# Four fused graph layers with norms: norm roots in VectorE steps, weight residues in nine pieces, last gates by halves

## What was changed

Only the two first norms still take their power on GpSimd, which now computes their shift too. All other norms compute the inverse root on VectorE, by an integer seed and two polynomials, in eight short stages that depend on each other, with the variance and some intermediate values in PSUM; the first graph's last norm is done for all four tiles at once. The weights come in the same three loads but are split in nine pieces; five of them, 1924 columns, have their low parts made by VectorE straight from the unscaled weights, four pieces of the convolution's taps by GpSimd, and the tap sums come in two halves with their low parts on VectorE. The second graph's last gates are multiplied by halves of the nodes in six banks. The lists of all five engines, the order of the loads among them, are new. In the diff the lists of the loads, of GpSimd, and the parts of VectorE's and TensorE's that the text speaks of are shown.

```diff
+BY_POWER = (0,)
+RSQRT_SEED = 1597463007.0
...
+ROOT_A1, ROOT_B1, ROOT_A2, ROOT_B2, ROOT = -0.90348227, 1.7067572, -4.24197631, 5.26529555, 13.31228798
...
-PIECES = [("gin1", "conv1"), ("msg", "hh"), ("conv2", "conv2")]
+LOADS = (("gin1", "conv1"), ("msg", "hh"), ("conv2", "conv2"))
+TAP = {k: WCOLS["conv2"][0] + k * C for k in (0, 5, 9, 13, 17)}
+PIECES = (("gin1",) + WCOLS["gin1"] + (0,), ("gin2", WCOLS["gin2"][0], WCOLS["conv1"][1], 0),
+          ("msg", WCOLS["msg"][0], WCOLS["se"][1], 1),
+          ("conv2", TAP[0], TAP[5], 2), ("conv2", TAP[5], TAP[9], 2), ("conv2", TAP[9], TAP[13], 2),
+          ("conv2", TAP[13], TAP[17], 2),
+          ("ih", WCOLS["ih_conv"][0], WCOLS["ih_nmp"][1], 1), ("hh",) + WCOLS["hh"] + (1,))
+BY_VECTOR = (0, 1, 2, 7, 8)
+TAP_HALF = TAPS // 2 * C // 2
...
-            b.rstd, b.shift, b.root = ([own(f"{n}{k}", [P, T]) for k in range(4)]
-                                       for n in ("rstd", "shift", "root"))
+            b.rstd, b.shift, b.root, b.minus_mean, b.guess, b.power = (
+                [own(f"{n}{k}", [P, T]) for k in range(4)]
+                for n in ("rstd", "shift", "root", "minus_mean", "guess", "power"))
+            small = [b.bank[k][:, N - 32:] for k in (0, 1, 1, 0)]
+            b.root_psum = [m[:, 0:4 * T] for m in small]
+            b.mean_var = [b.mean_var[k][:] if k in BY_POWER else
+                          m[:, 4 * T:6 * T].rearrange("p (t q) -> p t q", t=T) for k, m in enumerate(small)]
...
-            bank = (graph[0].bank[2], graph[0].bank[3], graph[g].bank[3], graph[g].bank[2])[t]
-            return bank[:, N - P:]
+            bank = (graph[g].bank[1], graph[g].bank[2], graph[0].bank[2], graph[0].bank[3])[t]
+            return bank[:, 0:P]
+        RESET, UPDATE, INPUT = range(3)
+        def gate_bank(g, gate, half):
+            first, last = graph[0].bank, graph[1].bank
+            if g < GRAPHS - 1:
+                return (first[1], first[0], first[2])[gate]
+            return ((last[1], first[2]), (last[0], last[3]), (last[2], first[3]))[gate][half]
...
-                (at_load, 0, 0), (x_load, 0), (edges_load, 0), (edges_load, 1), (consts_load,), (at_load, 0, 1),
-                (at_load, 0, 2), (at_load, 0, 3), (w_rel_load,), (w_gcn_load,), (x_load, 1), (at_load, 1, 0),
-                (rel_b_load,), (a_load, 0), (at_load, 1, 1), (bias_rows_load,), (w_back_load, 0), (a_load, 1),
+                (at_load, 0, 0), (consts_load,), (edges_load, 0), (edges_load, 1), (x_load, 0), (at_load, 0, 1),
+                (at_load, 0, 2), (at_load, 0, 3), (x_load, 1), (w_rel_load,), (at_load, 1, 0), (at_load, 1, 1),
+                (w_gcn_load,), (rel_b_load,), (bias_rows_load,), (a_load, 0), (w_back_load, 0), (a_load, 1),
                 (w_back_load, 1), (w_back_load, 2), (store, 0, 0), (store, 0, 1), (store, 1, 0), (store, 1, 1)])
             sp.wait_ge(s["stored"], 2 * 16 * GRAPHS)
...
-            def norm_root(g, k, some=range(T)):
-                b, t = graph[g], slice(some[0], some[-1] + 1)
-                pool.wait_ge(s[VAR_DONE[k]], norms_before(g, k, some) + 1)
+            def norm_power(g, k, half=None):
+                b, t = graph[g], norm_tiles(half)
+                pool.wait_ge(s[VAR_DONE[k]], norms_before(g, k, half) + 1)
                 pool.wait_ge(s["memsets_done"], MEMSETS)
                 step(p.tensor_scalar(b.root[k][:, t], b.mean_var[k][:, t, 1], LN_EPS * NORM_SCALE[k] ** 2,
                                      1.0 / NORM_GAIN[k] ** 2, ALU.add, ALU.mult))
+                step(p.tensor_scalar(b.minus_mean[k][:, t], b.mean_var[k][:, t, 0], -1.0, None, ALU.mult))
+                pool.wait_ge(pool_step, steps[0] - 1)
+                step(p.tensor_tensor(b.rstd[k][:, t], b.root[k][:, t], minus_half[:, t], ALU.pow))
                 stepped()
-                p.tensor_tensor(b.rstd[k][:, t], b.root[k][:, t], minus_half[:, t], ALU.pow)\
-                    .then_inc(s[ROOT_DONE[k]], 1)
-            def root_last(g, half):
-                norm_root(g, 3, range(HT * half, HT * (half + 1)))
+                p.tensor_tensor(b.shift[k][:, t], b.minus_mean[k][:, t], b.rstd[k][:, t], ALU.mult)\
+                    .then_inc(s[NORM_DONE[k]], 1)
             def x_and_bias(g):
                 if g == GRAPHS - 1:
                 nc.gpsimd.tensor_tensor(graph[g].x_bias, graph[g].x_in, rel_b, ALU.add).then_inc(s["x_bias_done"], 1)
             def weights_lo(piece):
-                a, b = WCOLS[PIECES[piece][0]][0], WCOLS[PIECES[piece][1]][1]
-                pool.wait_ge(s["w_back_scaled"], piece + 1)
+                a, b = PIECES[piece][1:3]
+                pool.wait_ge(s["w_back_scaled"], done_before(piece, False) + 1)
                 lo_part(w_lo[:, a:b], w_raw[:, a:b], w_hi[:, a:b]).then_inc(s["w_back_lo_done"], 1)
-            def sums_of_taps():
+            def sums_of_taps(half):
                 a, b = WCOLS["conv2"]
-                taps = w_raw[:, a + C:b].rearrange("p (j e c) -> p j e c", e=2, c=C)
-                pool.wait_ge(s["w_back_scaled"], len(PIECES))
-                nc.gpsimd.tensor_tensor(tap_sums[:].rearrange("p (j c) -> p j c", c=C), taps[:, :, 1], taps[:, :, 0],
+                taps = w_raw[:, a + C:b].rearrange("p (j e c) -> p j e c", e=2, c=C)[:, 4 * half:4 * half + 4]
+                pool.wait_ge(w_back_loaded[2], 16)
+                pool.wait_ge(s["w_back_scaled"], len(PIECES) - len(BY_VECTOR))
...
-                (constants,), (idents,), (vectors,), (x_scaled_last,), (gcn_fold,), (x_lo_last,), (gin_diagonal,),
-                (x_and_bias, 0), (norm_root, 0, 0), (w_gcn_lo,), (weights_lo, 0), (x_and_bias, 1), (norm_root, 1, 0),
-                (norm_root, 0, 1), (weights_lo, 1), (sums_of_taps,), (weights_lo, 2), (hidden_lo_first, 0),
-                (norm_root, 1, 1), (tap_sums_lo,), (norm_root, 0, 2), (hidden_lo_first, 1), (features, 0),
-                (h1_lo, 0), (h1_sum, 0), (h1_sum_lo, 0), (norm_root, 1, 2), (x3T_and_shift, 0), (features, 1),
-                (kernel_lo, 0, 0), (h1_lo, 1), (h1_sum, 1), (kernel_lo, 0, 1), (kernel_lo, 0, 2), (kernel_lo, 0, 3),
-                (x3T_and_shift, 1), (kernel_lo, 1, 0), (h1_sum_lo, 1), (kernel_lo, 1, 1), (kernel_lo, 1, 2),
-                (kernel_lo, 1, 3), (root_last, 0, 0), (root_last, 0, 1), (root_last, 1, 0), (root_last, 1, 1)])
+                (constants,), (idents,), (vectors,), (x_scaled_last,), (x_lo_last,), (gcn_fold,), (x_and_bias, 0),
+                (w_gcn_lo,), (weights_lo, 3), (weights_lo, 4), (x_and_bias, 1), (norm_power, 0, 0),
+                (norm_power, 1, 0), (sums_of_taps, 0), (gin_diagonal,), (weights_lo, 5), (sums_of_taps, 1),
+                (hidden_lo_first, 0), (hidden_lo_first, 1), (weights_lo, 6), (h1_sum, 0), (h1_lo, 0), (features, 0),
+                (h1_sum_lo, 0), (features, 1), (kernel_lo, 0, 0), (x3T_and_shift, 0), (h1_lo, 1), (h1_sum, 1),
+                (kernel_lo, 0, 1), (h1_sum_lo, 1), (x3T_and_shift, 1), (kernel_lo, 0, 2), (kernel_lo, 0, 3),
+                (kernel_lo, 1, 0), (kernel_lo, 1, 1), (kernel_lo, 1, 2), (kernel_lo, 1, 3)])
...
+            def w_back_lo(piece):
+                a, b = PIECES[piece][1:3]
+                dve.wait_ge(s["w_back_hi_done"], piece + 1)
+                lo_from(w_lo[:, a:b], w_raw[:, a:b], w_hi[:, a:b], SW).then_inc(s["w_vector_lo_done"], 1)
+            def tap_sums_lo(half):
+                dve.wait_ge(s["tap_hi_done"], half + 1)
+                lo_from(tap_part(w_lo, half), tap_sums[:, half * TAP_HALF:(half + 1) * TAP_HALF],
+                        tap_part(w_hi, half), 1.0).then_inc(s["tap_lo_done"], 1)
...
-            def norm_variance(g, k, some=range(T)):
-                b = graph[g]
-                dve.wait_ge(dve_step, norm_at[g, k])
-                for t in some:
+                    norm_at[g, k, None] = norm_at[g, k, t // HT] = step(v.bn_stats(graph[g].stats[k][:, t], src(t)))
+            def norm_variance(g, k, half=None):
+                b, tiles_t = graph[g], norm_tiles(half)
+                dve.wait_ge(dve_step, norm_at[g, k, half])
+                for t in range(T)[tiles_t]:
                     ins = v.bn_aggr(b.mean_var[k][:, t], b.stats[k][:, t])
-                ins.then_inc(s[VAR_DONE[k]], 1)
-            def norm_shift(g, k, some=range(T)):
-                b, t = graph[g], slice(some[0], some[-1] + 1)
-                dve.wait_ge(s[ROOT_DONE[k]], norms_before(g, k, some) + 1)
-                v.scalar_tensor_tensor(out=b.shift[k][:, t], in0=b.mean_var[k][:, t, 0], scalar=-1.0,
-                                       in1=b.rstd[k][:, t], op0=ALU.mult, op1=ALU.mult).then_inc(s[NORM_DONE[k]], 2)
-            def variance_last(g, half):
-                norm_variance(g, 3, range(HT * half, HT * (half + 1)))
-            def shift_last(g, half):
-                norm_shift(g, 3, range(HT * half, HT * (half + 1)))
+                if k in BY_POWER:
+                    ins.then_inc(s[VAR_DONE[k]], 1)
+                else:
```

(139 more changed lines are left out.)

242 lines of the change are left out of this document (112 added, 130 removed).

## The program it belongs to

```python
def _layernorm(x, axis=-1, eps=1e-05):
    m = jnp.mean(x, axis=axis, keepdims=True)
    v = jnp.var(x, axis=axis, keepdims=True)
    return (x - m) / jnp.sqrt(v + eps)

x = _layernorm(x + L0(x, adj))   # max over 7 relations (adj, adj transposed, shifts, eye) of A @ (x W_r), + b
x = _layernorm(x + L1(x, adj))   # batch norm, two GCN layers adj @ (h w) with leaky relu, skip GCN
x = _layernorm(x + L2(x, adj))   # GIN: ((1+eps) x + adj @ x) -> relu(h W1 + b1) W2 + b2
x = _layernorm(x + L3(x))        # below
```

```python
# L3: conv branch, kernel branch, GRU gates
h = relu(_bn(_conv1d(xc, conv1_w, 0)))
h = _bn(_conv1d(h, conv2_w, 8))            # 17 taps
x_conv = transpose(relu(h + xc), (0, 2, 1))
s = x @ w_se.T + b_se
A = exp(-dist(s)) * mask
msg = relu(x @ w_msg.T + b_msg)
x_nmp = einsum('bnm,bmd->bnd', A, msg)
gi = concatenate([x_conv, x_nmp], axis=-1) @ w_ih.T + b_ih
gh = x @ w_hh.T + b_hh
r = sigmoid(gi_r + gh_r)
z = sigmoid(gi_z + gh_z)
nn_ = tanh(gi_n + r * gh_n)
return (1.0 - z) * nn_ + z * x
```

## The kernel as it stood

| what | value |
|---|---|
| time, median of 3 runs | 139.82 us (138.88 to 139.85) |
| profiled execution, its own time | 140.03 us |
| its span on the slowest core, number 3 | 138.2 us |
| spans of the 8 cores | 135.7 to 138.2 us |
| PE busy | 113.1 us, 82% |
| DVE busy | 85.6 us, 62% |
| ACT busy | 77.6 us, 56% |
| POOL busy | 69.1 us, 50% |
| chain that ended last, by engine | POOL 31%, PE 29%, DVE 13%, issue 11%, ACT 9%, DMA 3% |

### One profiled run, no edit

The page is one execution under the profiler, slowest core; times in us unless marked ns, Lnnn a source line. Parts: engine busy times, 40 slices in busy tenths (PEclk is TensorE's granted clock), DMA queues, the critical chain, the costliest instruction groups (busy, mean ns, idle before and its releaser), DMA issues.

```text
span 138.2 us, 2220 instructions; the slowest of 8 cores (135.7 to 138.2 us)
## 1 busy us (share of the span) xinstructions
PE 113.1 (82%) x756; PEld 65.9 (48%) x756; DVE 85.6 (62%) x208; ACT 77.6 (56%) x166; POOL 69.1 (50%) x116
## 2 busy tenths in 40 slices
PE   6978975999979977879745959986999999999330
PEld 2367523564644634435332437873675675454110
DVE  0139984898858779775537561604646175876782
ACT  3349848923626316756547069116988495460822
POOL 7089996000036330644991906873698882302231
PEclk9999997799999999999996899999999999999955
DMA  4899999500000000000000000000000000000022
GB/s 105 163 281 278 308 325 343 193 5 0 5 0 5 0 0 0 0 0 5 0 0 0 0 0 5 0 0 0 0 5 2 0 0 5 0 0 0 0 76 76
DMA packets 4894, 7.55 MB, mean 55 GB/s; under 512 B 370, under 2 KB 2674, under 8 KB 4756
## 3 DMA queue, kind: packets, MB, share of 16 engines
q1 hardware_dynamic: 4884, 7.41, 18.0%
HBM read 6.89 MB, written 0.52 MB: 54 GB/s over the span
## 4 chain that ended last, share of the span: by engine, by line
POOL 31%; PE 29%; DVE 13%; issue 11%; ACT 9%; DMA 3%; SPq 1%; POOLq 1%; DVEq 0%
PE psum L1262 10%; POOL rstd L461 6%; POOL w_lo L370 5%; ACT pair_hi L664 4%; DMA const_sb<-in_consts_dram 3%; POOL pair_lo L370 3%; PE psum L1257 3%; PE psum L1258 3%; DVE shift L964 3%; DVE stats L947 2%; DVE row L992 2%; PE psum L1246 2%; POOL tap_sums L484 2%; PE psum L1248 2%; PE psum L1247 2%
## 5 line engine op out<-in xcount | busy, mean ns | idle before, releaser
L458 POOL TENSOR_SCALAR root<-mean_var 128x4 f32<-128x4 f32 (+1 forms) x10 | 1.9, 193 | 37.3 <-DVE mean_var L957 37.0
L964 DVE SCALAR_TENSOR_TENSOR shift<-mean_var,rstd 128x4 f32<-128x4 f32 (+1 forms) x10 | 4.0, 396 | 13.0 <-POOL rstd L461 13.0
L664 ACT ACTIVATE pair_hi<-row,shift,rstd 128x128 f16<-128x128 f32 x16 | 6.6, 482 | 9.3 <-DVE shift L964 9.3
L1257 PE MATMUL psum<-h_hi,w_hi 128*128 128x256 f16 (+1 forms) x52 | 11.8, 274 | 0.0
L1258 PE MATMUL psum<-h_hi,w_lo 128*128 128x256 f16 (+1 forms) x52 | 11.8, 272 | 0.0
L1252 PE MATMUL psum<-at_hi,pair_hi 128*128 128x512 f16 x24 | 10.0, 417 | 2.1 <-ACT pair_hi L664 1.6
L370 POOL TENSOR_TENSOR a_lo<-a_in,a_hi 128x512 f16<-128x512 f32 x8 | 9.6, 1211 | 3.7 <-ACT a_hi L571 3.7
L370 POOL TENSOR_TENSOR w_lo<-w_raw,w_hi 128x384 f16<-128x384 f32 (+3 forms) x4 | 9.3, 2333 | 2.4 <-ACT w_hi L571 2.4
L1253 PE MATMUL psum<-at_lo,pair_hi 128*128 128x512 f16 x24 | 9.9, 411 | 0.0
L461 POOL TENSOR_TENSOR rstd<-root,minus_half 128x4 f32<-128x4 f32 (+1 forms) x10 | 8.9, 895 | 0.8
L1262 PE MATMUL psum<-at_hi,pair_lo 128*128 128x512 f16 x32 | 9.2, 379 | 0.0
(11 more groups left out here) (248 smaller groups left out, 357.4 us busy)
## 6 DMA issues: line engine op xcount, KB each, us to landing
w_raw<-in_weights_dram SPq DMA_DIRECT2D x1, 1088.0 KB, 15.9
at_in<-in_adjT_dram SPq DMA_DIRECT2D x4, 256.0 KB, 5.3
at_in<-in_adjT_dram SPq DMA_DIRECT2D x2, 512.0 KB, 11.5
a_in<-in_adj_dram SPq DMA_DIRECT2D x2, 512.0 KB, 12.3
w_raw<-in_weights_dram SPq DMA_DIRECT2D x1, 642.0 KB, 14.0
row<-in_x_dram SPq DMA_DIRECT2D x2, 256.0 KB, 6.9
out_dram<-row SPq DMA_DIRECT2D x4, 128.0 KB, 1.8
w_raw<-in_weights_dram SPq DMA_DIRECT2D x1, 448.0 KB, 7.6
```

Of the source, the lines that this page charges most:

```text
L664: nc.scalar.activation(dst[:, t], src[:, t], ACT.Identity, scale=b.rstd[k][:, t:t + 1], bias=b.shift[k][:, t:t + 1]).then_inc(s[done], 1)
L964: v.scalar_tensor_tensor(out=b.shift[k][:, t], in0=b.mean_var[k][:, t, 0], scalar=-1.0, in1=b.rstd[k][:, t], op0=ALU.mult, op1=ALU.mult).t ...
L1257: nc.tensor.matmul(dst, weights[0], hi, start=start, stop=False)
```

## Expected

Bound, where the change acts, by a zigzag between engines, with norms queueing on GpSimd. Gains of 6.1 us on the path plus 0.5 at the end, less 1.8 of new waits: 139.8 - 4.8 = 135.0 us, range 132.0 to 138.9.

## Measured

Run time went down by 6.3%.

| | before | after |
|---|---|---|
| time, median | 139.83 us (138.88 to 140.35) | 130.96 us (130.32 to 131.30) |
| ratio after to before | | 0.9367, 95% interval 0.9304 to 0.9429 |
| span of the profiled core | 138.2 us (core 3) | 129.5 us (core 4) |
| TensorE busy | 113.1 us | 110.0 us |
| VectorE busy, instructions | 85.6 us, 208 | 94.1 us, 269 |

The change makes the kernel 8.9 us faster, outside the forecast range.

What follows compares the result with a forecast made beforehand.

Steps and rivals of the forecast that it cites:

- 6.6 us of terms: Whole kernel: 6.1 us on the path up to the x3 rows, start included, and 0.5 us at the end.
- 1.8 us of new waits: On a busier VectorE: about 1.8 of the 6.6 us gained was expected to come back as new waits.
- 0.9 us at the start: At the start, x's residue stands behind other GpSimd work; removing that was to gain 0.9 us.
- the stretched shift: Second norm, at 57.53: VectorE's shift takes 2.50 us beside GpSimd's low weights, 0.16 elsewhere; about 2.3 us to gain.
- the hidden residue: TensorE waits 1.9 us for this residue, which VectorE computes behind the second graph's second norm; all 1.9 us to gain.
- 1.0 for the x3 rows: TensorE waits 2.7 us for the x3 rows; about 1.0 us of that was to be gained.
- A norm on VectorE costs what a free GpSimd costs: Each norm moved: eight VectorE steps take 1.8 us, about GpSimd's time when free; only the queueing goes.
- The end, 0.5 us: At the end, half gates run one half's chain under TensorE, bounded by 3.0 us; interleaved norm steps leave 0.5 us.

Runs made afterwards that it cites:

- the last of these kernels: The kernel before with middle norms and weights moved, the taps' weights worked on at the changed kernel's times, TensorE's and VectorE's lists old: 141.95 us, ratio 1.0196.

## Review

### Why the prediction was wrong

The forecast was 135.0 us with a range from 132.0 to 138.9, by 6.6 us of terms less 1.8 us of new waits. Measured were 130.96 us. The direction was right; the size was not, and two of the terms that came out near their size did so by luck.

**The main cause.** The gain is 8.9 us, and no part that ran alone made it. Two things came together: new lists on the engines, and weight work on GpSimd that is short and does not lie beside VectorE's norm rows. With the new lists but the old norms, weights and gates the kernel took 147.1 us, 5.5% above the kernel before. With the middle norms and the weights moved but the old lists it took 142.4 us, 2.1% above it. With everything it is 6.3% below. Each half is shown by a number of its own:

- The hold. When only the weights were put back on GpSimd in the changed kernel, it took 141.8 us instead of 131.0, and VectorE's four row scalings took 6.22 us instead of 1.11, until GpSimd's 2176-column subtraction was over. When the same subtractions were then only cut to instructions of 256 columns, on the same engine at the same place, the kernel took 135.9 us. The ratios to the kernel before are 1.0136 and 0.9690: the length of GpSimd's instructions alone is worth 4.5%.
- The lists. The stretch from the first graph's first variance (where VectorE has the statistics of its first norm) to the second graph's x3 rows (where it scales the input of the last layer) took 55.34 us before and 45.54 us after; the half gates and the last norm come later. In the old lists, with the middle norms and the weights moved, and the work on the taps' weights at the changed kernel's times, so that the row scalings took 1.11 us, it took 54.28 us. So 1.06 of the 9.80 us came without the new lists, and 8.74 us only with them (in this share are also the loads' order, the shift of the first norms, which moved to GpSimd, and whatever my places for the moved work cost in the old lists). The new lists with the old norms and weights took 59.19 us.

What the lists do shows in the landmarks. In every kernel with the new lists the first variance of the second graph came 8.55 to 8.80 us behind that of the first, in every kernel with the old ones 11.46 to 12.59 us, wherever norms and weights were. This is a head start of the second graph and not yet time saved: the second variance of the first graph came at 55.90 us, before at 55.81. It pays in the next stretch, from there to the second graph's second variance, which took 9.40 us instead of 14.33; with the same lists and the old weights, whose instructions held VectorE there, it took 16.67.

**The step that failed: no term for the lists.** The forecast counted the new orders only for 0.9 us at the start and priced everything from the second norm to the x3 rows at 5.2 us, by three losses that the rows of the kernel before show (2.3 for the stretched shift, 1.9 for the hidden residue, 1.0 for the x3 rows). The stretch gave 9.80 us, of which only 1.06 came with the moved work in the old lists. Part of that work pays alone: the middle norms on VectorE in the old lists gave 1.3%. The weights moved in the old lists cost 2.8%. In order, an engine gains nothing from work that is ready earlier if its list asks for it late.

**The 2.3 us of the stretched shift: right cause, and more general than told.** The shift took 0.16 us after, where it took 2.50. But the instruction was not special. When only the middle norms were moved in the kernel before, another step with both inputs in SBUF took 2.45 us beside the same GpSimd subtraction, and the row scalings, which read one SBUF tile, were held too: 1.11 us of them became 3.11, 3.85, 4.09, 6.22, 9.06 and 9.07 us in six of the kernels, by what stood beside them on GpSimd. The Trainium skill, "SBUF — State Buffer", section "Who interferes with whom", says that VectorE in certain modes, or with two inputs in SBUF against a GpSimd instruction that reads SBUF, contends with GpSimd for a pair of ports to SBUF, and that whoever comes second "**fully blocks**" until the other's instruction is over. The traces agree: the rows ended at 66.66 us, GpSimd's instruction at 66.06, and reductions from PSUM beside such an instruction kept their 1.08 us (two in 2.08 us at 42.78 in the kernel before, beside 2.36 us of GpSimd's subtractions from 42.63).

**The hidden residue and the x3 rows, 1.9 + 1.0 us.** Both waits are off the list of the longest. The x3 rows were the term that was too small: from the second graph's second variance to its x3 rows 17.87 us passed instead of 23.61, which is 5.74 us. In the old lists with norms and weights moved this part took 20.55 and 22.15 us. One piece of it is plain: the x3 rows came 2.50 us sooner behind their variance, since GpSimd no longer had the norm behind other work (it waited 3.40 us for GpSimd before).

**The 1.8 us of new waits on VectorE: right in size, by luck.** They did not come as queueing. VectorE is busy for 20.63 of 25 us from 57 to 82 us, and TensorE is still busy for 3.4 us more there. From the x3 rows to the end the span grew by 1.88 us, because TensorE had more left to do when they came, 38.2 us against 35.4, and was full: busy for 31.70 of the 31.85 us up to the first graph's last sum. The sum of it all is 0.78 us at the start, 9.80 us up to the x3 rows, less 1.88 us behind them: 8.70 us of span.

**A norm on VectorE costs what a free GpSimd costs: right.** The eight steps took from 72.02 to 73.65 us, 1.6 us where 1.8 was estimated. With all powers back on GpSimd, at places where it is mostly idle, the kernel took 132.9 us, ratio 0.9528 against 0.9367; in the old lists the middle norms moved alone gave 1.3%. So freeing the norms from the queue is worth 1.3 to 1.6%, a small part of the whole.

**The start, 0.9 us: right in size, by luck.** The first variance came 0.78 us earlier on the cores compared, but on the eight cores of one execution it comes at 35.92 to 38.41 us before and 34.42 to 37.63 us after. The cause was not the one named: the wait of 0.9 us for the residue of the second graph's x is off the list, and in its place TensorE waits 2.8 us for that of the first graph's x.

**The end, 0.5 us.** With the new lists, the old norms and the old weights, half gates instead of whole ones brought the second half of the last sum 1.15 us sooner behind the x3 rows (39.88 us against 41.03), twice the term. In the changed kernel this can't be read from the span, as the second half of the last sum came 2.36 us sooner behind the first graph's, but that one 2.84 us later behind the x3 rows. What follows the last sum took 1.40 us longer; 0.95 us of it lie behind the last instruction of an engine, with the stores, and only 0.45 us ahead of it, with the norm's steps.

**The clock, not in the forecast.** TensorE was busy for 3.1 us less, though it ran 24 matmuls more. Before, its granted clock was 0.70 of the full 2.4 GHz from 72 to 77 us, behind 5 us in which it was busy for only 2.86; after, from 57 to 113 us it stays at full. With the weights put back the stall on the held rows was followed by 10 us at 0.50, that is 1.2 GHz, on the slowest core, and by 10 us at 0.87 on another core with the same hold; the stage that followed took 18.95 us on the one and 15.62 us on the other. A stall can cost its own length and 3.3 us more.

**What stays open.** Which entries of the new lists matter, whether TensorE's or VectorE's list does more, and what the loads' order, the first norms' shift and the last norm do by themselves, was not tried. The old lists with moved work were run with places of my choosing for the moved work; the last of these kernels ran at a clock of 0.50 from 72 to 77 us and took 1.7 us longer than the kernel before in the stage in which two of its weight pieces stand. So 142 us is not the best that the old lists allow.

### What to carry to other kernels

Before moving work between GpSimd and VectorE, look for small VectorE instructions whose duration is that of a GpSimd instruction beside them: cut the GpSimd instruction, or put it where VectorE reduces from PSUM or waits. In a kernel whose engines run fixed lists, price the lists as a change of their own: the same kind of move gained 6.3% with lists written for it and lost 2% in the old ones. Compare landmarks of both problems in flight, since a head start of one is no gain until the other profits from it. And look for the give-back in the engine that is already full: here the span grew by 1.88 us behind the x3 rows, where TensorE had 2.8 us more left to do.
